# Two additions of a recurrent state stage: from VectorE into TensorE's accumulation, with ScalarE copying the sums out

**Profile.** The page is one execution under the profiler, slowest core; times in us unless marked ns, Lnnn a source line. Parts: engine busy times, 40 slices in busy tenths (PEclk is TensorE's granted clock), DMA queues, the critical chain, the costliest instruction groups (busy, mean ns, idle before and its releaser), DMA issues.

```text
span 1076.9 us, 18722 instructions
## 1 busy us (share of the span) xinstructions
PE 894.4 (83%) x6778; PEld 675.2 (63%) x6778; DVE 681.6 (63%) x2151; ACT 675.1 (63%) x1422; POOL 87.3 (8%) x108
## 2 busy tenths in 40 slices
PE   4988988899998879657478989889999798885767
PEld 3666766686777657345356666667777675663555
DVE  3767765536363665975974898383645545778684
ACT  2857755749697977522155687476887879780303
POOL 5010000120001100000001000101100100000000
PEclk9889989899999989889668999999999999996989
DMA  8022023244021404006003022042601200130400
GB/s 288 2 76 51 2 53 72 50 142 93 1 67 40 124 1 99 1 0 167 1 1 118 3 47 54 0 94 80 162 22 38 68 25 21 33 67 1 98 1 19
DMA packets 33737, 61.40 MB, mean 57 GB/s; under 512 B 4336, under 2 KB 25456, under 8 KB 31152
## 3 DMA queue, kind: packets, MB, share of 16 engines
q1 hardware_dynamic: 27088, 37.22, 14.5%
q0 software_dynamic: 5712, 20.58, 5.7%
q10 hardware_dynamic: 848, 2.43, 0.6%
HBM read 51.33 MB, written 8.88 MB: 56 GB/s over the span
## 4 chain that ended last, share of the span: by engine, by line
PE 28%; DVE 16%; ACT 8%; issue 3%; DMA 2%; POOL 1%; SPq 0%; DVEq 0%; POOLq 0%; ACTq 0%
PE psL L677 8%; PE psL L684 4%; PE psB L766 4%; DVE stk L1469 4%; ACT pq L1048 3%; PE psL L822 3%; PE psO L784 2%; ACT pt L1058 2%; PE psA L753 2%; DVE pq L1312 2%; PE psL L705 1%; DVE stk L1472 1%; DVE psA L1303 1%; DVE stk L1465 1%; PE psL L950 1%
## 5 line engine op out<-in xcount | busy, mean ns | idle before, releaser
L1048 ACT ACTIVATE pq<-pq,rmax 128x256 f32<-128x256 f32 (+1 forms) x640 | 325.7, 555 | 37.1 <-DVE rmax L1312 35.0
L1312 DVE CUSTOM_DVE_ANT_0 pq<-psA,pm 128x256 f32<-128x256 f32 (+1 forms) x512 | 229.5, 488 | 140.1 <-PE psA L738 136.4
L1058 ACT ACTIVATE pt<-psB 128x512 f32<-128x512 f32 x384 | 229.8, 601 | 85.6 <-PE psB L766 85.1
L766 PE MATMUL psB<-ident,pq 128*128 128x128 f32 x1536 | 247.2, 289 | 23.8 <-ACT pt L1058 23.6
L766 PEld LDWEIGHTS psB<-ident,pq 128*128 128x128 f32 x1536 | 182.6, 147 | 81.5 <-ACT pt L1058 53.3
L677 PE MATMUL psL<-actT,place 128*128 128x256 f32 x416 | 106.9, 413 | 7.1 <-issue 4.7
L784 PE MATMUL psO<-pt,pm 128*32 128x128 f32 (+1 forms) x2048 | 107.2, 339 | 6.5 <-ACT pt L1058 6.3
L738 PE MATMUL psA<-stk 96*128 96x256 bf16 (+1 forms) x512 | 98.7, 277 | 7.1 <-DVE rmax L1312 5.1
L677 PEld LDWEIGHTS psL<-actT,place 128*128 128x128 f32 x416 | 84.4, 209 | 26.4 <-issue 12.7
L753 PE MATMUL psA<-stk 16*128 16x256 f32 (+1 forms) x512 | 80.2, 433 | 12.1 <-DVE rmax L1312 12.1
L705 PE MATMUL psL<-ident,tok 128*128 128x128 f32 x160 | 29.1, 310 | 67.2 <-DVE tok L1258 57.1
(11 more groups left out here) (156 smaller groups left out, 1102.6 us busy)
## 6 DMA issues: line engine op xcount, KB each, us to landing
stk<-scr_v SPq DMA_DIRECT2D x8, 1024.0 KB, 9.2
place<-in_W_w POOLq DMA_DIRECT2D x4, 1024.0 KB, 6.8
place<-in_W_m POOLq DMA_DIRECT2D x4, 1024.0 KB, 7.8
scr_q<-stk SPq DMA_DIRECT2D x8, 384.0 KB, 2.7
stk<-scr_q SPq DMA_DIRECT2D x8, 384.0 KB
stk<-scr_q SPq DMA_DIRECT2D x8, 256.0 KB
scr_kc<-stk SPq DMA_DIRECT2D x4, 384.0 KB, 2.7
stk<-scr_kc SPq DMA_DIRECT2D x4, 384.0 KB, 4.9
```

The costliest lines, as they stand in the source:

```text
L766: mm = pe.matmul(t[:, j * P:j * P + P], p[:, j * P:j * P + P], ident[:, :], is_transpose=True, start=(j == 0), stop=True, skip_group_check ...
L1048: ins = act.activation(p[:, j * keys:j * keys + keys], p[:, j * keys:j * keys + keys], ACT.Exp, bias=z.rmax[:, col:col + 1], scale=-1.0)
L1058: act.activation(pt_tile(r, i % 4), psB[n % T_RING][:, :], ACT.Copy).then_inc(p_full.sem, 1)
L1312: ins = dve.tensor_tensor_reduce(pq_tile(q)[:, j * keys:j * keys + keys], s[:, j * keys:j * keys + keys], low, 1.0, -NEG, ALU.add, ALU.min ...
```

**Starting point.**

| what | value |
|---|---|
| median of 3 runs | 1075.96 us (1075.77 to 1086.15) |
| the profiled execution | 1078.97 us, span 1076.9 us |
| mean granted TensorE clock | 0.930 |
| PE busy | 894.4 us (83%), 6778 instructions |
| PEld busy | 675.2 us (63%) |
| DVE busy | 681.6 us (63%), 2151 instructions |
| ACT busy | 675.1 us (63%), 1422 instructions |
| POOL busy | 87.3 us (8%) |
| chain that ended last | PE 28%, DVE 16%, ACT 8%, issue 3% |

**Computes.**

```python
a = k_t[..., :, None] * v_t[..., None, :]
out = einsum('bhi,bhij->bhj', r_t, u * a + s)     # a bonus term (u * a) and the state's term (s)
s = a + w_t[..., :, None] * s
...
og = groupnorm(out) * gn_w + gn_b                 # mean and variance over 8 values of a head
x1 = x + og * g @ Wo.T                            # residual
xc = layernorm(x1) ...                            # and a second mixing stage behind it
```

**Change tried.** Step r8: after the hsum products TensorE multiplies the identity by z.t2 (two products of 128x256), accumulating in the same bank; ScalarE copies the bank to z.t0. Step r11: TensorE first multiplies the identity by z.res[0], and the projection accumulates on it; ScalarE copies the bank to z.res[1]. VectorE's two additions are removed, its layer norm waits for ScalarE's copy, and GpSimd's wait for the addition is dropped.

```diff
-    "r8": "so d", "r9": "gT d", "r10": "gB a",
-    "r11": "wo d", "r12": "ln6 a", "r13": "fk a", "r14": "fr a", "r15": "fv d",
+    "r8": "so a", "r9": "gT d", "r10": "gB a",
+    "r11": "wo a", "r12": "ln6 a", "r13": "fk a", "r14": "fr a", "r15": "fv d",
...
                 yield "n6"
-                added(it, z, "wo")
                 power(it, z, 6)
...
                             mm = pe.matmul(t[q * 32:q * 32 + 32, jh * S:jh * S + S],
-                                       hsum[:, i * 32:i * 32 + 32], z.kv_a[i][:, 4 * jh + q, :], start=(i == 0), stop=(i == 1),
+                                       hsum[:, i * 32:i * 32 + 32], z.kv_a[i][:, 4 * jh + q, :], start=(i == 0 and jh == 0), stop=False,
                                        skip_group_check=True)
+                for c in range(C):
+                    mm = pe.matmul(t[:, c * S:c * S + S], ident[:, :], z.t2[:, c * S:c * S + S], start=False, stop=True,
+                                   skip_group_check=True)
                 mm.then_inc(lin_full.sem, 1)
...
-                tokens(it, z, "wo", c2(z.t2), W["o"])
+                t = lin(it, z, "wo")
+                for tc in range(C):
+                    pe.matmul(t[:, tc * H:tc * H + H], ident[:, :], z.res[0][:, tc * H:tc * H + H], start=True, stop=False)
+                    for kc in range(C):
+                        mm = pe.matmul(t[:, tc * H:tc * H + H], c2(z.t2)[:, kc, tc * P:tc * P + P], W["o"][:, kc, :],
+                                       start=False, stop=(kc == C - 1))
+                mm.then_inc(lin_full.sem, 1)
...
+                yield "r8"
+                plain(it, z, "so", z.t0)
...
+                yield "r11"
+                plain(it, z, "wo", z.res[1][:, :])
...
+                if l == 6:
+                    dve.wait_ge(lin_act.sem, LIN_OUT[z.b(it), "wo"])
                 stats(it, z, src, eps)
...
-                yield "r8"
-                t = full(it, z, "so")
-                dve.tensor_tensor(z.t0, t[:, :], z.t2, ALU.add).then_inc(lin_dve.sem, 1)
...
-                yield "r11"
-                t = full(it, z, "wo")
-                dve.tensor_tensor(z.res[1][:, :], t[:, :], z.res[0][:, :], ALU.add).then_inc(lin_dve.sem, 1)
-                dve.wait_ge(lin_dve.sem, LIN_OUT[z.b(it), "wo"])
-
                 yield from norm(it, z, 6, z.res[1], 1e-5)
```

**Forecast.** The prediction took a chain of small steps to bound the kernel, TensorE near its limit (894 of 1077 us busy). Terms: +3.3 +4.2 -3.0 = +4.5 us; forecast 1080.0 us, 8 in 10 between 1075.5 and 1086.0.

**After the run.** Run time went up by 0.86%.

| kernel | median | ratio to before (95% interval) |
|---|---|---|
| before | 1075.96 us (19 runs, 1069.93 to 1088.88) | 1 |
| changed | 1085.20 us (19 runs, 1077.66 to 1092.77) | 1.0086 (1.0067 to 1.0105) |

The change costs 0.86%, about 9.2 us.

What follows compares the result with a forecast made beforehand.

Steps and rivals of the forecast that it cites:

- The mechanism: Both additions, four batches: identity products stand behind the hsum products or on top of the projection, lengthening the path on TensorE.
- The price of one pair: Each addition moved to TensorE: two 128x256 fp32 identity products, about 0.9 us at full clock, up to 1.9 us at half speed.
- the 3.0 us counted as given back: Batch 1, other lane's attention: VectorE's waits for projection and first addition mostly go; 3 us of some 5 counted as won.
- the faster exits: Copy out of PSUM: from 0.69 us on VectorE to 0.60 on ScalarE; 4 x 0.1 us taken off the second addition.
- The rival: Batch 1's overlapped attention: VectorE sets the pace, all 5 us return, products hide in idle time in batches 1 and 2; 1074 us.
- the discount for batch 2: Batch 2, beside the other lane's chain: only 0.6 us for the first addition and 0.5 us for the second, less 0.1.
- The last batch: Batch 3: slow hsum products, so 1.3 us taken for the first addition's products, 1.2 in the sum; second addition 1.2 us.
- The term of batch 1's projection: Second addition in batch 1: identity products come on top of the 3.73 us projection on the chain, plus 1.8 us.
- both gross terms: Costs of the two additions, +3.3 and +4.2 us with faster exits included, against 3.0 us given back by VectorE's vanished waits.

**Why the prediction was right in direction and range, and short by half in size.**

**The main cause** of the 9.2 us is TensorE's added work: sixteen fp32 products with the identity, two for each of two additions in each of four batches. With the products left out and ScalarE still copying, the kernel took 1076.81 us (ratio 0.9981, 0.9948 to 1.0015) where the full change took 1085.20 us (1.0086, 1.0067 to 1.0105): a difference of 1.05%, 11.3 us. With the products kept and VectorE copying the sums out, it took 1088.60 us (1.0106, 1.0058 to 1.0155): 11.4 us. Two pairs of kernels give one price, some 1.4 us for each pair of products; compared at equal granted clock (an estimate, from the 7.6 us by which the time of the kernel before falls for each 0.01 of it), it is 9.1 and 9.6 us, some 1.2 us for each pair.

**The mechanism held.** The prediction said that the products lengthen the path where it is serial, and the chain of the changed kernel has all eight pairs on it, 10.5 us in sum, from 1.06 us at the full clock to 1.74 us in the last batch's projection. Issued ahead of TensorE's waits instead, the same products left the chain of the last batch, whose stretch between two norms fell from 48.93 us to 45.49 us (45.93 before the change), and the kernel took 1079.51 us (1.0041).

**The price of one pair came out near the forecast.** Eight fp32 instructions took 1.89 us on the timeline before, so four were put at 0.9 us, and up to 1.9 us at half speed; the groups took 1.06 to 1.07 us at the full clock and 1.24 to 1.74 us where it was lower for part of them.
The Trainium skill, "FP8 and Floating Point Precision", section TensorE Precision Notes, says that true FP32 takes four passes through the array; four passes of 256 columns at 2.4 GHz are an estimate of 0.43 us for one product, and the trace agrees: two products of batch 1's projection (four instructions) took 0.86 us of the chain at the full clock, 0.43 us each.

**The step that failed most is the 3.0 us counted as given back** in batch 1, where VectorE's waits for TensorE go. With the faster exits the forecast had 3.8 us returned (3.0 us of waits, twice 0.4 us of exits) against 8.3 us of products. The runs have 2.1 us against 11.3 us, or at equal clock about 1 us against 9: ScalarE's exit and VectorE's relief together are worth 0.2% with the products (1.0106 against 1.0086) and 0.2% without them, no more than their intervals resolve. For batches 0 and 1 the prediction's terms come to 1.2 us net; with the change in these two batches alone the kernel took 1082.70 us, 5.3 us more (at least 2.0). VectorE is free earlier, as forecast: it no longer stands 2.21 us in front of batch 1's projection and works on two score tiles of the other lane meanwhile. But that wait was read at a granted clock of 0.50, and ScalarE, which makes the lane's exponentials, stood 4.00 us there before and still 3.06 us after. Why so little of the relief reaches the end is not shown. The rival, by which VectorE sets the pace and all comes back (1074 us), falls: with VectorE relieved and no products at all, only 0.2% was won.
The Trainium skill, "VectorE: DVE Perf Modes", section on the TRN2 errata, has a table by which a PSUM exit of 512 elements would take, as estimates, 0.57 us on ScalarE and 0.66 us on VectorE; the trace has 0.60 and 0.69 us, each 0.03 us longer, and the same gap of 0.09 us.

**The other step that failed is the discount for batch 2.** The prediction put only 1.0 us on it (0.6 and 0.5 us, less 0.1), because it runs beside the other lane's chain. It cost 1.89 us: the stretch to its last norm grew from 24.91 us to 26.80 us, and to 26.76 us where batches 2 and 3 alone were changed. Both pairs of products were on the chain there, 1.06 and 1.24 us. TensorE's busy time in that stretch rose from 20.15 to 22.74 us (granted clock 0.88 and 0.84), 2.59 us more for 1.89 us more time. Issuing the products early won nothing there (27.25 us), as TensorE had no gap just ahead of them. In this stretch work added to the engine that serves two lanes was paid almost in full.

**The last batch was sized well.** Forecast 2.3 us net; its two groups added 3.00 us up to the last norm, of which 0.64 us came back behind it, 2.36 us. The term of batch 1's projection was not: 1.8 us of products were forecast, at half speed, and 1.06 us was measured, as that projection ran at the full clock in the changed kernel's trace.

**The range held partly by its width.** The sum of the prediction gives 4.5 us and its forecast 4.0 us; 9.2 us were measured, and the time lies 0.8 us inside the upper end, since both gross terms were off in the same way.

**Rejected: the exit by ScalarE as the cause.** With that exit alone the kernel was no slower than before.

**Open.** Between the norms that bound the changed stages the traces show 1.6 us for batches 0 and 1 (scatter 1.8 us) and 4.6 us for batches 2 and 3: 6.2 of the 9.2 us. By the times of the kernels with one pair changed it is 5.3 and 5.8 us, at equal clock about 4.7 and 4.4 us, so the traces miss some 3 us in the first pair. Both traces with the change had the higher granted clock in that stretch (0.84 and 0.85, against 0.83), so that part of the cost does not show; one trace for each kernel cannot place it more closely.

**What to carry to other kernels.**

An addition on the way out of PSUM is nearly free, since the exit has to be made anyway (VectorE took 0.69 us with it and 0.69 us for a bare copy, ScalarE 0.60 us for a bare copy); the same addition as two fp32 identity products took 1.1 us of TensorE's path at the full clock and 1.7 us at half. Move it only where TensorE has idle time at that very point, and then issue the product ahead of the wait, so that it fills the idle time. Where two lanes share TensorE, count its added work at nearly full price, also off the chain that one reads: in batch 2 the two groups' 2.3 us cost 1.9 us. And do not count an engine's vanished wait as time won: here 3.0 us of such waits were forecast to come back, and some 1 to 2 us did, the faster exits included, less than the intervals resolve.

**What the runs showed of the hardware that was not expected.**

Stretches of identical instructions differ between executions by more than half of this change's effect: the first 397.81 us of the kernel before took 391.21 us in the kernel with batches 0 and 1 changed, though no instruction of that stretch differs, and the unchanged middle took 318.22 us at a granted clock of 0.99 and 324.15 us at 0.97. Over whole executions of the kernel before the mean granted clock ran from 0.919 to 0.936, and the time fell by some 7.6 us for each 0.01 of it (47 executions). A single pair of traces, 5.4 us apart in span, could therefore not have placed a cost of 9 us; the stretch between two norms right at the changed steps, which repeated to 0.2 us in batch 2, could.

A copy by VectorE out of PSUM takes as long as its addition of a second operand: 0.69 us each for 128x512 fp32.
